# VectorE's evictions of the second half's Gram tiles of block 0, placed between the compares for block 1

## The chip, the cores and the metric

The kernel runs on one core of one Trainium2 chip. What is measured is the device time of one execution in microseconds (us), and the median of several executions is compared. The core's engines work in parallel, each through its own queue in order, and wait for each other by semaphores: TensorE (PE: matmuls and transposes), VectorE (DVE), ScalarE (ACT), GpSimd (POOL: here it issues the gathers) and SyncE (SP: it issues the other DMAs).

## What is computed

The reference is the interaction tower of a recommendation model: 26 embedding rows for each of 2048 samples, the products of all pairs of the 27 vectors, and three layers. Cut to what matters:

```python
e = jnp.stack([tbl_0[ids[:, 0]], ..., tbl_25[ids[:, 25]]], axis=1)   # (2048, 26, 128)
T = jnp.concatenate([r_dense[:, None, :], e], axis=1)                # (2048, 27, 128)
Z = jnp.einsum('bnd,bmd->bnm', T, T)
z = Z[:, iu0, iu1]                                # the 351 pairs with n < m
h = jnp.concatenate([z, r_dense], axis=1)         # (2048, 479)
h = jnp.maximum(h @ W_top1 + b_top1, 0.0)         # 512
h = jnp.maximum(h @ W_top2 + b_top2, 0.0)         # 256
y = h @ W_top3                                    # (2048, 1)
```

All of it is in float32. The tables have 1,000 to 125,000 rows of 128 values.

## The kernel before

The 2048 samples go through in 8 blocks of 256 (`NB`, `BS`), each in two halves of 128 (`TB`). A block has two sources of rows. For 17 fields GpSimd issues one indirect DMA for each field and half (L359), 34 for a block and 272 in all; TensorE transposes each gathered 128 x 128 tile (L381), one transpose for one gather, in groups of four (the fifth group has one). For the 9 fields with small tables TensorE looks the rows up itself: VectorE compares the field's indices with the row numbers (`onehot_half`, L719 or L727) and so makes a one-hot matrix, and 16 matmuls (L394, eight of the table's high part and eight of its low part) multiply it with the table in SBUF. The one-hot matrices are made in units of two fields, a unit in two halves of four compares each; a ring holds two units (`RING`), so a unit's compares wait until the lookups of the unit two before are done. A block has five units (the last with one field).

The transposed and looked-up rows meet in `fieldsT`. From it TensorE makes the Gram tiles (`grams`, L408): 8 tiles a block, `m` = 0 to 7, each of 8 groups of four samples (16 matmul records in the trace), tiles 0 to 3 for the first half and 4 to 7 for the second. Tile m goes to the PSUM buffer `gram_ps[m % 2]`, so two tiles are in flight, and before tile m is made, `gram_waits` waits until tile m - 2 is evicted by both engines that evict it. A tile holds four quarters (`quad_out`): ScalarE copies quarters 1 to 3 to `gram` (L596), VectorE quarter 0 (L782). The buffer `gram` serves both halves: before tile 4 is evicted, both engines wait for `pairs_moved[0]`, the end of the nine DMAs that SP issues (L265) to bring the first half's pairs from `gram` to `pairs`.

The layers of a block are done in the next: `pairs_high` (ScalarE, L582) and `pairs_low` (VectorE, L760) split the pairs in a high and a low part, then come layer 1 (L427 to L429), 2 (L461) and 3 (L469).

Each engine's order is written out by hand. At the end of block 0 TensorE makes tiles 4 to 7 and then goes to block 1: lookup, four transposes, lookup, and so on. The first of these lookups, that of field 4 (in the third unit), needs a bank that ScalarE empties (L554) when all eight tiles of block 0 are made; the lookup of field 6 is the first to need the fourth unit. Ahead of the end of block 0 the lookups of fields 0 to 3 of block 1 are already done. VectorE has at this place the last two weight splits (L787), then the compares of block 1's third and fourth unit, four halves, then its quarter of tiles 4 to 7, and then block 1, which begins with the dense field (L743).

For block n from 1 on, TensorE does the first two groups of transposes of block n + 1 (its first half) between tiles 5 and 6 of block n, the third and fourth in one piece behind tile 7, and the fifth one lookup later. GpSimd's gathers wait only until the tile that they overwrite, of the block before, has been transposed.

Of the kernel before, what the change touches and what calls it, by code (L numbers as in the profile page):

```python
# [52 lines left out]
def dlrm_tower(nc, dense, ids, ids_t, gather_tables, onehot_tables, w1, b1, w2, b2, w3, out):  # L53
    D, B = dense.shape
    BS = 256
    NB = B // BS
# [17 lines left out]
    NH = NG // TB  # L74
# [5 lines left out]
    RING = 2  # L80
# [40 lines left out]
    with ExitStack() as ctx:  # L121
# [103 lines left out]
        def last_block(n):  # L225
            return n == NB - 1
# [13 lines left out]
        def quad_out(n, q, m):  # L240
            b = q * GR + m % NH * GT
            of = gram_ps[m % 2][FS * q:FS * q + NI, :, q * NI:(q + 1) * NI].rearrange("p g i -> p i g")
            return gram_of(n, m // NH)[:, :, b:b + GT], of
# [4 lines left out]
        def in_last(n, m):  # L248
            return last_block(n) and m >= NH
# [453 lines left out]
        def _(eng):  # L703
# [27 lines left out]
            def fields_out(n, h, g):  # L731
                if (TURNS[n][h] + g) % 2 == 1:
                    to, of = turned_to(n, h, g)
                    eng.wait_ge(turned, TURNS[n][h] + g + 1)
                    if g < 2 and n > 0:
                        eng.wait_ge(gram_made, NG * (n - 1) + NH * (h + 1))
                    eng.tensor_copy(to, of).then_inc(turned_out[1], 1)  # L737
# [25 lines left out]
            def weighted_h2(n):  # L763
                assert C2 == 2
                eng.wait_ge(bank_out, NUMBER["layer2", n, 0] + 1)
                eng.tensor_scalar(h2[:, 0, :], h2[:, 0, :], w3_sb[:, 0:1], None, ALU.mult).then_inc(h2_weighted, 1)
                eng.wait_ge(bank_out, NUMBER["layer2", n, 1] + 1)
                eng.wait_ge(h2_weighted, n + 1)
                eng.scalar_tensor_tensor(h2[:, 1, :], h2[:, 1, :], w3_sb[:, 1:2], h2[:, 0, :], ALU.mult, ALU.add)\
                   .then_inc(h2_summed, 1)  # L770

            def gram_out(n, m):
                eng.wait_ge(gram_made, NG * n + m + 1)
                if m == NH and not last_block(n):
                    eng.wait_ge(pairs_moved[0], 16 * len(MOVES) * (n + 1))
                elif m == 0 and n > 0:
                    eng.wait_ge(pairs_moved[1], 16 * len(MOVES) * n)
                elif m == 0:
                    eng.wait_ge(lo_made, NO)
                for q in LAST_DVE_QUADS if in_last(n, m) else DVE_QUADS:  # L780
                    to, of = quad_out(n, q, m)
                    eng.tensor_copy(to, of).then_inc(gram_out_dve, 1)  # L782

            def split_low(f):
                whole, hi, lo = unit(f)
                eng.wait_ge(hi_made, f + 1)
                eng.tensor_tensor(lo, whole, hi, ALU.subtract).then_inc(lo_made, 1)  # L787
# [7 lines left out]
            for n in range(NB):  # L795
# [60 lines left out]
                if n == 0:  # L856
                    for f in (NO, NO + 1):
                        split_low(f)
                    for i in range(2 * RING):
                        onehot_half(1, ahead)  # L860
                        ahead += 1
                if 0 < n < NB - 1:
                    weighted_h2(n - 1)
                for m in range(NH, EARLY_AT):
                    gram_out(n, m)
                if 0 < n < NB - 1:
                    for g in range(EARLY):
                        fields_out(n + 1, 0, g)
                for m in range(EARLY_AT, NG):
# [72 lines left out]
```

## Time and profile before

| what | value |
|---|---|
| median of 3 runs | 401.1 us (400.93 to 401.35) |
| profiled execution | 402.82 us |
| its span | 401.0 us |
| PE busy | 366.4 us (91%) |
| PEld busy | 354.2 us (88%) |
| DVE busy | 244.2 us (61%) |
| ACT busy | 177.3 us (44%) |
| POOL busy | 275.9 us (69%) |
| PE's share of the chain that ended last | 83% |

The span is the time from the first to the last record of the profiled execution; 1.82 us of its time lie around it. The granted clock of TensorE is given as a share of 2.4 GHz: 1.00 is 2.4 GHz and 0.50 is 1.2 GHz. A row of a timeline has the start, the duration from the first start to the last end of what is merged in it, the engine and line, what is written from what, and in square brackets the idle time of the engine before it and what ended it ("issue" is a wait for nothing that the profile shows).

### The profile page before, as it was taken

How to read it: one execution, taken by the hardware profiler on the slowest of the kernel's cores; microseconds unless marked ns; L12 is line 12 of the kernel's file. 1: busy time of each engine (PE TensorE's matmuls, PEld its weight loads, DVE VectorE, ACT ScalarE, POOL GpSimd, SP SyncE). 2: the span in 40 equal slices, each digit the busy share in tenths (PEclk: the TensorE clock that was granted, in tenths of full speed). 3: DMA queues.
4: the chain of work that ended last, by engine and by line, in shares of the span. 5: the costliest groups of instructions: out<-in, count | busy, mean ns of one | idle time of the engine just before them, and what ended most of it. 6: DMA issues, size and time to landing. Idle time of an engine off the chain costs nothing.

```text
span 401.0 us, 7863 instructions
## 1 busy us (share of the span) xinstructions
PE 366.4 (91%) x2976; PEld 354.2 (88%) x2976; DVE 244.2 (61%) x502; ACT 177.3 (44%) x390; POOL 275.9 (69%) x287
## 2 busy tenths in 40 slices
PE   0868993979999999999999999999999999999976
PEld 0857993979999999999999999999999999999965
DVE  4999756267628882596529782687439781752410
ACT  3551432544445452644455353544354353544422
POOL 6787777777777777777777777777777777730320
PEclk9998996799999999999999999999999999999989
DMA  7876223262222523252223523252224423210110
GB/s 265 311 257 200 55 70 115 60 194 56 66 75 68 184 54 85 61 182 66 68 71 85 173 54 88 57 194 55 70 69 110 143 58 82 67 33 2 22 20 0
DMA packets 22530, 39.55 MB, mean 99 GB/s; under 512 B 6954, under 2 KB 14415, under 8 KB 22494
## 3 DMA queue, kind: packets, MB, share of 16 engines
q0 software_dynamic: 9184, 18.00, 16.6%
q1 hardware_dynamic: 13170, 21.00, 16.4%
q8 instruction: 24, 0.39, 0.4%
q14 instruction: 12, 0.10, 0.1%
q10 hardware_dynamic: 140, 0.07, 0.1%
HBM read 35.94 MB, written 0.01 MB: 90 GB/s over the span
## 4 chain that ended last, share of the span: by engine, by line
PE 83%; ACT 6%; DMA 4%; issue 3%; DVE 2%; SPq 1%; DVEq 1%; ACTq 0%
PE layer L394 31%; PE gram_ps L408 27%; PE layer L461 6%; PE turned L381 5%; PE layer L427 3%; PE layer L429 3%; PE layer L428 3%; DMA h<-in_tables 3%; ACT fieldsT L554 2%; ACT gram L596 2%; ACT fieldsT L547 1%; DVE onehot L727 1%; DMA pairs<-rows 1%; PE layer L469 1%; DVEq L729 0%
## 5 line engine op out<-in xcount | busy, mean ns | idle before, releaser
L359 POOL DMA_INDIRECT rows<-in_table,gather_ids x272 | 269.4, 990 | 84.0 <-issue 81.1
L394 PE MATMUL layer<-onehot,table_hi 128*128 128x256 f32 x576 | 143.2, 289 | 18.5 <-DVE table_lo L787 9.9
L394 PE MATMUL layer<-onehot,table_lo 128*128 128x256 f32 x576 | 140.3, 284 | 0.0
L394 PEld LDWEIGHTS layer<-onehot,table_hi 128*128 128x128 f32 x576 | 110.5, 192 | 21.7 <-issue 18.1
L408 PE MATMUL gram_ps<-fieldsT 128*122 128x104 f32 x1024 | 121.0, 273 | 8.0 <-DVE gram L782 6.5
L408 PEld LDWEIGHTS gram_ps<-fieldsT 128*122 128x122 f32 x1024 | 117.2, 191 | 11.7 <-issue 10.9
L394 PEld LDWEIGHTS layer<-onehot,table_lo 128*128 128x128 f32 x576 | 110.7, 192 | 0.0
L719 DVE TENSOR_SCALAR onehot<-ids_all,row_number 128x513 fp32r<-128x513 int32 (+1 forms) x168 | 97.4, 646 | 6.9 <-PE layer L394 3.7
L596 ACT ACTIVATE gram<-gram_ps 26x208 f32<-26x208 f32 x180 | 60.7, 337 | 73.6 <-PE gram_ps L408 42.9
L554 ACT ACTIVATE fieldsT<-layer 128x256 f32<-128x256 f32 x70 | 43.7, 633 | 65.1 <-PE layer L394 58.6
L727 DVE TENSOR_SCALAR onehot<-ids_all,row_number 128x512 fp32r<-128x512 int32 (+1 forms) x152 | 65.2, 483 | 9.0 <-issue 3.3
L782 DVE COPY gram<-gram_ps 26x208 f32<-26x208 f32 x60 | 20.5, 358 | 78.3 <-PE gram_ps L408 46.4
L381 PE MATMUL turned<-ident,rows 128*128 128x128 f32 x272 | 40.8, 273 | 0.0
L737 DVE COPY fieldsT<-turned 128x512 f32<-128x512 f32 (+1 forms) x40 | 25.9, 648 | 23.6 <-PE turned L381 22.6
L381 PEld LDWEIGHTS turned<-ident,rows 128*128 128x128 f32 x272 | 32.0, 144 | 0.0
L461 PE MATMUL layer<-h,w_sb 128*128 128x256 f32 x128 | 28.9, 379 | 0.0
L547 ACT ACTIVATE fieldsT<-turned 128x512 f32<-128x512 f32 (+1 forms) x40 | 27.5, 687 | 2.4 <-PE turned L381 1.7
L461 PEld LDWEIGHTS layer<-h,w_sb 128*128 128x128 f32 x128 | 23.7, 190 | 2.9
L427 PE MATMUL layer<-pairs_hi,w_hi 126*128 126x256 f32 (+1 forms) x84 | 23.8, 283 | 2.5 <-DVE pairs L760 2.5
L605 ACT ACTIVATE h<-layer,b_sb 128x256 f32<-128x256 f32 x28 | 13.3, 475 | 27.5 <-PE layer L429 27.5
L429 PE MATMUL layer<-pairs_hi,w_lo 126*128 126x256 f32 (+1 forms) x84 | 23.7, 282 | 0.0
L428 PE MATMUL layer<-pairs,w_hi 126*128 126x256 f32 (+1 forms) x84 | 23.5, 280 | 0.0
(69 smaller groups left out, 207.9 us busy)
## 6 DMA issues: line engine op xcount, KB each, us to landing
ids_all<-in_ids_t SPq DMA_DIRECT2D x8, 778.5 KB
rows<-in_table,gather_ids POOLq DMA_INDIRECT x272, 2.6
ids_all<-in_ids_t SPq DMA_DIRECT2D x8, 519.0 KB, 4.5
gram<-in_tables SPq DMA_DIRECT2D x7, 512.0 KB, 5.6
h<-in_tables SPq DMA_DIRECT2D x2, 512.0 KB, 4.8
denseT<-in_dense SPq DMA_DIRECT2D x8, 128.0 KB
h<-in_w SPq DMA_DIRECT2D x4, 256.0 KB, 3.1
pairs<-gram SPq DMA_DIRECT2D x15, 39.0 KB
```

The lines of the kernel that those rows point to most:

```text
L359: eng.indirect_dma_start(rows[:, h, f, :], None, gather_tables[f], bass.IndirectOffsetOnAxis(ap=gather_ids[:, n * TB + h, f:f + 1], axis=0))\
L381: mm = eng.transpose(turned_ps[t % 2][:, at:at + P], rows[:, h, f, :], ident[:, :])
L394: mm = eng.matmul(bank(use)[:, 0:BS], part[:, f, half * HC + c, :], onehot[:, u % RING, half * HC + c, f % UNIT * BS:(f % UNIT + 1) * BS], ...
L408: mm = eng.matmul(gram_ps[m % 2][0:GM, g, 0:QUADS * NI], left, right, start=True, stop=True)
L427: eng.matmul(ps, w_hi, hi, start=(first and k == tiles[0]), stop=False)
L428: eng.matmul(ps, w_hi, lo, start=False, stop=False)
L429: mm = eng.matmul(ps, w_lo, hi, start=False, stop=(last and k == tiles[-1]))
L461: mm = eng.matmul(bank(use)[:, 0:BS], w2_sb[:, k, c * P:(c + 1) * P], h1[:, k, :], start=(k == 0), stop=(k == C1 - 1))
L554: eng.activation(fieldsT[:, :, :, NI - f].rearrange("p (h g) q -> p h q g", g=GR), layer_ps[k % 2][:, 0:BS].rearrange("p (h q g) -> p h q ...
L596: eng.activation(to, of, ACT.Copy).then_inc(gram_out_act, 1)
L719: mm = eng.tensor_scalar(onehot[:, u % RING, c, 0:ROWS_OF * row] .rearrange("p (r s) -> p r s", s=row), indices[:, :, 0:row], row_number[: ...
L727: eng.tensor_scalar(onehot[:, u % RING, c, 0:size], ids_all[:, j * PAIR:j * PAIR + size], row_number[:, c:c + 1], None, ALU.is_equal)
```

## The change

In the branch of block 0 behind `dense_parts`, VectorE's loop over four halves of compares is replaced by a loop that has these four halves with evictions between them: none before the first half, tiles 4 and 5 before the second, tile 6 before the third and tile 7 before the fourth. A `continue` then leaves block 0, and the conditions `0 < n` behind it become needless. No other engine's program is touched.

```diff
                 if n == 0:
                     for f in (NO, NO + 1):
                         split_low(f)
-                    for i in range(2 * RING):
+                    for tiles in ((), (NH, NH + 1), (NH + 2,), (NH + 3,)):
+                        for m in tiles:
+                            gram_out(0, m)
                         onehot_half(1, ahead)
                         ahead += 1
-                if 0 < n < NB - 1:
+                    continue
+                if n < NB - 1:
                     weighted_h2(n - 1)
                 for m in range(NH, EARLY_AT):
                     gram_out(n, m)
-                if 0 < n < NB - 1:
+                if n < NB - 1:
                     for g in range(EARLY):
                         fields_out(n + 1, 0, g)
                 for m in range(EARLY_AT, NG):
```

VectorE's queue of the kernel before, from the last splits of block 0 (L787) to the first work of block 1 (L743); L727 are compares, L782 the evictions of tiles 4 to 7:

```order
 L787 TENSOR_TENSOR w_lo<-h,w_hi 128x512 [waits hi_made] x2
 L727 TENSOR_SCALAR onehot<-ids_all,row_number 128x512 [waits onehot_half_used,ids_all_loaded1]
 L727 TENSOR_SCALAR onehot<-ids_all,row_number 128x512 x3
 L727 TENSOR_SCALAR onehot<-ids_all,row_number 128x512 [waits bank_made,ids_all_loaded1]
...
 L782 COPY gram<-gram_ps 26x26x8 [waits pairs_moved0,gram_made]
 L782 COPY gram<-gram_ps 26x26x8 [waits gram_made] x3
 L743 COPY fieldsT<-denseT 128x2x4x32 [waits gram_made,dense_loaded]
```

The same place of the changed kernel:

```order
 L787 TENSOR_TENSOR w_lo<-h,w_hi 128x512 [waits hi_made] x2
 L727 TENSOR_SCALAR onehot<-ids_all,row_number 128x512 [waits onehot_half_used,ids_all_loaded1]
 L727 TENSOR_SCALAR onehot<-ids_all,row_number 128x512 x3
 L782 COPY gram<-gram_ps 26x26x8 [waits pairs_moved0,gram_made]
 L782 COPY gram<-gram_ps 26x26x8 [waits gram_made]
 L727 TENSOR_SCALAR onehot<-ids_all,row_number 128x512 [waits bank_made,ids_all_loaded1]
 L727 TENSOR_SCALAR onehot<-ids_all,row_number 128x512 x3
 L782 COPY gram<-gram_ps 26x26x8 [waits gram_made]
...
 L782 COPY gram<-gram_ps 26x26x8 [waits gram_made]
...
 L743 COPY fieldsT<-denseT 128x2x4x32 [waits gram_made,dense_loaded]
```

The evictions moved up: that of tile 4, with its wait for the pair transfers, stands behind 4 compares instead of 16, tile 6's behind 8 and tile 7's behind 12; the last 4 compares now stand behind all four evictions.

## Rows read from the trace of the kernel before

**Rows 1.** Waits of TensorE, whole span: total us, times, longest:

```profile
PE layer L394 <- DVE table_lo L787: 9.9, 1, 9.9
PE gram_ps L408 <- DVE gram L782: 6.5, 1, 6.5
```

**Rows 2.** Timeline of TensorE (start us, us, what, count, idle before), 57 to 81 us:

```profile
57.65 3.63 PE L408 MATMUL gram_ps<-fieldsT 128*122 128x104 f32 x32 [0.51 <-issue]
67.83 6.79 PE L408 MATMUL gram_ps<-fieldsT 128*122 128x104 f32 x32 [6.55 <-DVE gram L782]
75.37 0.38 PE L394 MATMUL layer<-onehot,table_hi 128*128 128x256 f32 x1 [0.75 <-ACT fieldsT L554]
...
77.39 0.60 PE L381 MATMUL turned<-ident,rows 128*128 128x128 f32 x4
...
80.09 0.37 PE L394 MATMUL layer<-onehot,table_hi 128*128 128x256 f32 x1
```

**Rows 3.** Timeline of VectorE, 59 to 72 us:

```profile
59.25 1.84 DVE L727 TENSOR_SCALAR onehot<-ids_all,row_number 128x512 fp32r<-128x512 int32 x4
61.29 1.95 DVE L727 TENSOR_SCALAR onehot<-ids_all,row_number 128x512 fp32r<-128x512 int32 x4 [0.19 <-issue]
63.42 1.84 DVE L727 TENSOR_SCALAR onehot<-ids_all,row_number 128x512 fp32r<-128x512 int32 x4 [0.19 <-issue]
65.46 1.68 DVE L727 TENSOR_SCALAR onehot<-ids_all,row_number 128x512 fp32r<-128x512 int32 x4 [0.19 <-issue]
67.32 0.64 DVE L782 COPY gram<-gram_ps 26x208 f32<-26x208 f32 x2 [0.19 <-issue]
71.47 0.36 DVE L782 COPY gram<-gram_ps 26x208 f32<-26x208 f32 x1 [3.50 <-PE gram_ps L408]
```

**Rows 4.** Timeline of ScalarE, 61 to 75 us:

```profile
62.19 2.14 ACT L596 ACTIVATE gram<-gram_ps 26x208 f32<-26x208 f32 x6 [5.29 <-DMA pairs<-gram]
...
74.72 0.60 ACT L554 ACTIVATE fieldsT<-layer 128x256 f32<-128x256 f32 x1 [2.19 <-PE gram_ps L408]
```

**Rows 5.** Stretches of TensorE: us, busy (records), granted clock, DMA share, GB/s:

```profile
34.50:36.50 2.00, 0.08 (x1) 1.00 0.78 262
...
37.00:40.00 3.00, 3.00 (x16) 0.50 0.84 274
...
63.00:64.00 1.00, 0.00 (x0) 1.00 0.92 326
64.00:65.00 1.00, 0.00 (x0) 0.56 0.71 234
65.00:68.00 3.00, 0.17 (x1) 0.50 0.14 40
68.00:74.00 6.00, 6.00 (x30) 0.50 0.21 55
...
89.50:92.00 2.50, 2.47 (x21) 1.00 0.28 96
```

**Rows 6.** Timeline of TensorE at 36 to 41 and at 89 us:

```profile
36.54 0.36 PE L394 MATMUL layer<-onehot,table_hi 128*128 128x256 f32 x1 [1.97 <-issue]
...
39.87 0.89 PE L381 MATMUL turned<-ident,rows 128*128 128x128 f32 x5
...
89.53 0.36 PE L427 MATMUL layer<-pairs_hi,w_hi 126*128 126x256 f32 x1 [2.48 <-DVE pairs L760]
```

**Rows 7.** The gathers (L359) of 0 to 113.5 us; last row, of 107 to 114:

```profile
L359 POOL DMA_INDIRECT rows<-in_table,gather_ids x84: 941/947/2058, 2.8 to 113.0; - x84
...
  issue: 24.7, 81
...
DMA to landing us min/median/max: 2.4/2.9/6.4
...
DMA to landing us min/median/max: 2.6/3.1/3.6
```

**Rows 8.** The transposes (L381) of 0 to 120.5 us, and their timeline there:

```profile
L381 PE MATMUL turned<-ident,rows x84: 270/272/415, 15.2 to 120.3; 128*128 128x128 f32 x84
...
119.54 1.03 PE L381 MATMUL turned<-ident,rows 128*128 128x128 f32 x8
```

**Rows 9.** Block 3: the gathers (L359) of 0 to 157 us and the transposes:

```profile
L359 POOL DMA_INDIRECT rows<-in_table,gather_ids x118: 941/947/2058, 2.8 to 156.9; - x118
...
164.20 1.04 PE L381 MATMUL turned<-ident,rows 128*128 128x128 f32 x8
```

## The prediction

> **What bounds the kernel now.** I read the waits of TensorE over the whole span first: the few idle spells of TensorE are listed there with what ended them. TensorE is busy for 366.4 of 401.0 us, so only its own waits and its clock can give time back. The longest wait is 9.9 us at the start, for the first table's low part; the second is one wait of 6.5 us of the Gram matmuls (L408) for VectorE's eviction (L782) [rows 1]. The change is aimed at this one. The timelines of the three engines at this place show why it is there. TensorE finishes tiles 4 and 5 of block 0 at 57.65 + 3.63 = 61.28 and begins tile 6 at 67.83, after 6.55 us of idleness [rows 2]. Tile 6 goes to the PSUM buffer of tile 4, so it needs tile 4 evicted by both engines. ScalarE's two tiles (six activations) start at 62.19, when the pair transfers have landed, and take 2.14 us, so its quarters of tile 4 are out at 62.19 + 1.07 = 63.26 [rows 4]. VectorE meanwhile makes 16 compares in four groups of four from 59.25 to 67.13 and copies tile 4 only at 67.32 to 67.68 [rows 3]; TensorE resumes 0.15 us later. Then a second cost shows: the 32 matmuls of tiles 6 and 7 take 6.79 us, where the 32 of tiles 4 and 5 took 3.63 [rows 2]. The table by stretches says that the granted clock went from 1.00 (2.4 GHz) to 0.50 (1.2 GHz) during the idle spell and stayed there from 65 to past 74 us [rows 5].
>
> **The change, part by part.**
> *VectorE's order.* It adds and removes no instruction; the same 16 compares and 4 copies run in another order. The first group of four ends at 59.25 + 1.84 = 61.09. VectorE then waits for the pair transfers, which ended ScalarE's wait at 62.19 [rows 4]. The two copies take 0.64 [rows 3], so tile 4 is out by 62.55 and both by 62.83. ScalarE, at 63.26, is now the last: TensorE begins tile 6 at 63.26 + 0.15 = 63.41 and not at 67.83, 4.42 us sooner.
> *Tiles 6 and 7.* Behind that, the two tiles cost 3.63 at 2.4 GHz and 6.79 at 1.2 GHz [rows 2]. Tile 5 is out of ScalarE at 64.33, before tile 7 can begin, at either clock. The first lookup matmul of block 1 starts 75.37 - 74.62 = 0.75 us behind tile 7, through ScalarE's copy at 74.72 [rows 2, 4]; that link stays. So it starts at 63.41 + 3.63 + 0.75 = 67.79 in the best case (7.58 us sooner) and at 63.41 + 6.79 + 0.75 = 70.95 in the worst (4.42 sooner). In the trace the clock falls within 64 to 65 us, that is about 3 us after TensorE went idle [rows 5]; with work from 63.41 on the idle spell is 2.13 us. Spells of this length went both ways: behind 1.97 us at 34.5 to 36.5 the clock was 0.50, behind 2.48 us before 89.53 it was 1.00 [rows 5, 6]. I take something between the two ends, about 6 us sooner, and need no better, as the gathers below show.
> *The clock rule.* The Trainium skill (TensorE: Matmul & The Clock Gate, Part 1: The HAM clock gate) says that the throttled state is the default and that only activity releases it. By that rule alone each idle spell would be followed by slow work, and the place would give 4.42 us and not 7.58; the trace agrees for two of the three spells named and not for the third.
> *What is queued behind the new waits on VectorE.* The last three groups of compares now stand behind copies that wait for the transfers and for tiles 6 and 7. From 62.83: a group with its gap 1.95 + 0.19 to 64.97; tile 6 is made at 63.41 + 1.82 = 65.23 and copied in 0.36 to 65.59; a group (0.19 + 1.84) to 67.62; tile 7, made at 67.04, copied to 67.98; the last group (0.19 + 1.68) to 69.85. The lookups that need the fourth unit start two steps behind the first lookup: 80.09 - 75.37 = 4.72 us [rows 2], so at 67.79 + 4.72 = 72.51. Cover 2.7 us; at the low clock both sides move together. So the delayed compares cost nothing. Without this cover each us of lateness would cost TensorE one. ScalarE's and SP's queues keep their order, and the second set of pair transfers, issued when tile 7 is out, moves with it.
> *The gathers.* GpSimd's queue is passed by nothing, and it does not follow TensorE: its gathers start every 1.25 us, and of the 84 idle spells before the first 84 gathers 81 are "issue" [rows 7]. So gather times stay put when TensorE moves ahead, and TensorE can only gain what it has in hand over them. The scarcest place is the fourth group of transposes of block 2's first half. A block has 34 gathers and 34 transposes, and this group ends with transpose 2 x 34 + 16 = 84. The 84th transpose starts at 120.3 [rows 8]; the 84th gather starts at 113.0 [rows 7]. From issue to landing a gather takes 2.4 us at least and 2.9 as the median of these 84; of the six around it, 2.6 at least, 3.1 median and 3.6 at most [rows 7]. I take 2.85, near the one median and short of the other, and 0.15 for the release: TensorE cannot pass this point before 113.0 + 2.85 + 0.15 = 116.0, which is 4.3 us sooner than 120.3. With 2.4 and 3.6 it is 4.7 and 3.5. The shift that arrives, 4.42 to 7.58, is at least as large as 4.3, and the rest of it turns into a new wait of TensorE of 0.1 to 3.3 us here, in pieces of about 1.25 us between transposes. The same count in block 3: the 118th gather starts at 156.9 and its group of transposes at 164.20 [rows 9], with its last some 0.76 later, as in block 2; 164.96 - 156.9 - 2.85 = 5.2 us in hand, more than 4.3. A block takes TensorE 164.96 - 120.3 = 44.7 us there and the gathers 156.9 - 113.0 = 43.9, so each later block has more in hand than the last, and nothing takes the 4.3 away.
> *Sum.* The profiled execution took 402.82 us, 401.0 of them span. 4.3 less is a span of 396.7. The median of the runs, 401.1, is 1.7 under the profiled execution; with the same difference the forecast is **396.8 us**.
>
> **The rivals.**
> *The gathers' wait costs the clock (faster, but less).* The new wait before transpose 84 is up to 3.3 us long, and the 6.55 us spell and the one of 1.97 us both ended in slow work [rows 5]. Price: a lookup of 16 matmuls at 1.2 GHz takes 3.33 us (36.54 to 39.87) and one at 2.4 GHz 2.02 [rows 2, 6], so 1.3 for a short slow stretch; the long stretch in rows 2 cost 6.79 - 3.63 = 3.2. Nothing later hides it. Gain 4.3 less 1.3 to 3.2: 398.1 to 400.0 us. For it: the spell can be as long as or longer than one that did it. Against it: if TensorE is slow already at tiles 6 and 7, or behind the wait that ends at 89.53 [rows 6], less arrives here and the wait shrinks to a us or two; a slow stretch ahead of this point is paid out of time that the gathers would take anyway.
> *The gathers don't hold TensorE.* If a gather lands much sooner than its median, or the count is off, up to 7.6 us stay: 393.5 to 396.0. Against it: the count of 84 to 84 in the rows.
> *Another wait takes the place at once.* If TensorE's tile 6 waits for something that the old wait covered (ScalarE slowed by VectorE's copies from the same buffers, say), the gain could vanish: 400.3 to 401.9. Against it: ScalarE's six activations ran at 62.19 in any case, and in other tiles the two engines evict side by side as a rule.
> *Slower.* The mechanism is the clock once more, behind the new wait in block 2: each us of work at 1.2 GHz costs half a us, so 4.3 us of gain are eaten after 8.6 us of slow work, and the kernel is slower by a measurable amount (0.8 us) after 10.2: above 401.9 us. The longest slow stretch of the trace has 6.8 us of work in it, which speaks against it.
>
> **How the numbers follow.** Forecast of 4.3 (3.5 to 4.7): 0.56. Gathers' wait with a slow stretch: 0.24. Gathers don't hold: 0.09. Nothing gained: 0.07. Slower: 0.04. The range of 395.9 to 400.0 holds the first two, 0.80, with little of the third. A measurement of this kernel can tell about 0.2% (0.8 us) from no change: faster by more 0.89, within it 0.07, slower 0.04.
>
> **What would show it.** Right: TensorE's wait at 61.28 ends near 63.4, on ScalarE; VectorE's copies of tiles 4 and 5 stand at about 62.2; the first lookup of block 1 starts between 67.8 and 71.0; TensorE waits in block 2 before transpose 84, released by a gather, near 116.0, and from there on all of TensorE's rows stand some 4.3 us ahead; gathers start when they did. Wrong: no wait for gathers in block 2 and a shift of over 5 us; a stretch with clock 0.50 after 116 us; VectorE's fourth unit later than the lookup that needs it; or gathers that have moved.

## The result and the profile after

| | before | changed | |
|---|---|---|---|
| median of 10 runs each | 401.88 us (400.93 to 403.49) | 400.10 us (399.81 to 401.35) | ratio 0.9956, 95% interval 0.9938 to 0.9973 |
| profiled execution | 402.82 us | 400.00 us | |
| its span | 401.0 us | 398.2 us | |

The kernel became faster, by 0.44% or 1.8 us in the medians and by 2.8 us between the two profiled executions. The forecast was 4.3 us and 396.8 us; the measured time lies 0.1 us above the range of 395.9 to 400.0. The three runs of before that were known had a lower median (401.1) than the ten of the comparison (401.88).

The wait at which the change is aimed is gone as foreseen. TensorE's timeline of the changed kernel (columns as in rows 2), answering to [rows 2]:

```profile
57.47 3.63 PE L408 MATMUL gram_ps<-fieldsT 128*122 128x104 f32 x32 [0.52 <-issue]
63.06 5.31 PE L408 MATMUL gram_ps<-fieldsT 128*122 128x104 f32 x32 [1.97 <-ACT gram L596]
69.14 0.38 PE L394 MATMUL layer<-onehot,table_hi 128*128 128x256 f32 x1 [0.77 <-ACT fieldsT L554]
...
83.29 0.36 PE L427 MATMUL layer<-pairs_hi,w_hi 126*128 126x256 f32 x1 [2.48 <-DVE pairs L760]
```

TensorE resumes at 63.06, ScalarE being the last, and the first lookup of block 1 starts at 69.14 and not at 75.37: 6.2 us sooner, between the two ends of 4.42 and 7.58. Its clock over the stretches (columns as in rows 5), answering to [rows 5]:

```profile
63.00:64.00 1.00, 0.94 (x9) 1.00 1.00 371
64.00:67.00 3.00, 3.00 (x18) 0.53 0.32 87
67.00:68.00 1.00, 1.00 (x9) 0.71 0.00 0
68.00:84.00 16.00, 12.75 (x107) 1.00 0.45 141
84.00:85.00 1.00, 1.00 (x10) 0.82 0.30 74
85.00:88.00 3.00, 3.00 (x16) 0.50 0.19 44
```

The clock still went to 1.2 GHz after the shorter idle spell, for some 3.4 us, and again behind the wait of 2.48 us, where it had stayed at 2.4 GHz before. So of the 6.2 us that TensorE is ahead at 69.14, 4.7 are left at block 1's next transposes (90.59 us, before 95.32). Then come the new waits for gathers. TensorE's timeline at the end of block 1 and in block 2:

```profile
106.75 1.50 PE L381 MATMUL turned<-ident,rows 128*128 128x128 f32 x7
108.46 0.33 PE L381 MATMUL turned<-ident,rows 128*128 128x128 f32 x1 [0.21 <-DMA rows<-in_table,gather_ids]
...
112.41 3.56 PE L408 MATMUL gram_ps<-fieldsT 128*122 128x104 f32 x32
115.80 1.23 PE L381 MATMUL turned<-ident,rows 128*128 128x128 f32 x7
117.94 0.33 PE L381 MATMUL turned<-ident,rows 128*128 128x128 f32 x1 [0.91 <-DMA rows<-in_table,gather_ids]
```

The gain goes in two steps. The first eight transposes for block 2 (106.75) still start 4.7 us sooner than before (111.48), but they take 1 us longer, with gathers landing between them, so that the 32 Gram matmuls behind them are only 3.7 us ahead (112.41, before 116.15). Of the next eight, the last, number 84, waits 0.91 us for its gather, at the place that the prediction named, but it starts at 117.94 and not at 116.0. Before, it stood at 120.3 [rows 8]. From here on TensorE is 2.4 us ahead and not 4.3. The page of the changed kernel has a new term in the chain that ended last:

```profile
PE 71%; POOL 12%; issue 6%; ACT 5%; DMA 4%; SPq 1%; DVE 0%; ACTq 0%
```

Why the gather is late is seen in GpSimd's timeline from the 46th gather on, where before the rule was 0.95 us a gather and 0.30 between two:

```profile
64.52 0.95 POOL L359 DMA_INDIRECT rows<-in_table,gather_ids  x1 [0.30 <-issue]
65.77 2.02 POOL L359 DMA_INDIRECT rows<-in_table,gather_ids  x1 [0.30 <-issue]
68.10 2.38 POOL L359 DMA_INDIRECT rows<-in_table,gather_ids  x1 [0.30 <-issue]
70.79 0.94 POOL L359 DMA_INDIRECT rows<-in_table,gather_ids  x1 [0.31 <-issue]
...
77.04 1.61 POOL L359 DMA_INDIRECT rows<-in_table,gather_ids  x1 [0.30 <-issue]
```

and beside it VectorE's, answering to [rows 3]:

```profile
61.96 0.64 DVE L782 COPY gram<-gram_ps 26x208 f32<-26x208 f32 x2 [1.05 <-DMA pairs<-gram]
62.53 1.93 DVE L727 TENSOR_SCALAR onehot<-ids_all,row_number 128x512 fp32r<-128x512 int32 x4
65.72 0.36 DVE L782 COPY gram<-gram_ps 26x208 f32<-26x208 f32 x1 [1.26 <-PE gram_ps L408]
66.02 1.66 DVE L727 TENSOR_SCALAR onehot<-ids_all,row_number 128x512 fp32r<-128x512 int32 x4
68.41 0.36 DVE L782 COPY gram<-gram_ps 26x208 f32<-26x208 f32 x1 [0.74 <-PE gram_ps L408]
68.70 1.66 DVE L727 TENSOR_SCALAR onehot<-ids_all,row_number 128x512 fp32r<-128x512 int32 x4
```

The 47th gather ends at 67.79, the compares beside it at 67.68; the 48th ends at 70.48, the compares at 70.36. Both gathers end 0.11 to 0.12 us behind a group of four compares. Counted from the first, the 49th gather starts at 70.79 where it had started at 68.81 before, the 55th at 78.95 for 76.35, and the 84th at 115.39 for 113.03: 2.36 us later. It lands by 117.94, 2.55 us after its start.

### The profile page after: what moved, and what is told of

Same layout as the page of the kernel before. It is cut to its first block, busy times and chain, and to the rows that moved or that the text cites. A ratio compares the mean times of both kernels' runs of the same rounds, so it can differ in the third digit from the quotient of the medians.

```text
span 398.2 us, 7863 instructions
## 1 busy us (share of the span) xinstructions
PE 367.1 (92%) x2976; PEld 354.2 (89%) x2976; DVE 244.0 (61%) x502; ACT 177.4 (45%) x390; POOL 278.2 (70%) x287
## 4 chain that ended last, share of the span: by engine, by line
PE 71%; POOL 12%; issue 6%; ACT 5%; DMA 4%; SPq 1%; DVE 0%; ACTq 0%
PE layer L394 28%; PE gram_ps L408 22%; POOL rows L359 12%; PE layer L461 5%; PE turned L381 4%; PE layer L427 3%; PE layer L429 3%; PE layer L428 3%; DMA h<-in_tables 3%; ACT fieldsT L554 2%; ACT gram L596 1%; DMA pairs<-rows 1%; ACT fieldsT L547 1%; PE layer L469 1%; DMA rows<-in_table,gather_ids 1%
## 5 line engine op out<-in xcount | busy, mean ns | idle before, releaser
L359 POOL DMA_INDIRECT rows<-in_table,gather_ids x272 | 271.6, 999 | 84.1 <-issue 80.8
L408 PE MATMUL gram_ps<-fieldsT 128*122 128x104 f32 x1024 | 119.5, 271 | 3.3 <-ACT gram L596 2.0
L408 PEld LDWEIGHTS gram_ps<-fieldsT 128*122 128x122 f32 x1024 | 115.7, 189 | 7.0 <-issue 4.2
L727 DVE TENSOR_SCALAR onehot<-ids_all,row_number 128x512 fp32r<-128x512 int32 (+1 forms) x152 | 65.2, 483 | 8.3 <-DMA ids_all<-in_ids_t 3.1
L782 DVE COPY gram<-gram_ps 26x208 f32<-26x208 f32 x60 | 20.5, 358 | 75.7 <-PE gram_ps L408 42.3
L381 PE MATMUL turned<-ident,rows 128*128 128x128 f32 x272 | 42.0, 275 | 1.3 <-DMA rows<-in_table,gather_ids 1.1
L381 PEld LDWEIGHTS turned<-ident,rows 128*128 128x128 f32 x272 | 32.3, 144 | 2.4 <-DMA rows<-in_table,gather_ids 2.4
```

Source lines behind the costliest of these rows:

```text
L359: eng.indirect_dma_start(rows[:, h, f, :], None, gather_tables[f], bass.IndirectOffsetOnAxis(ap=gather_ids[:, n * TB + h, f:f + 1], axis=0))\
L381: mm = eng.transpose(turned_ps[t % 2][:, at:at + P], rows[:, h, f, :], ident[:, :])
L408: mm = eng.matmul(gram_ps[m % 2][0:GM, g, 0:QUADS * NI], left, right, start=True, stop=True)
L727: eng.tensor_scalar(onehot[:, u % RING, c, 0:size], ids_all[:, j * PAIR:j * PAIR + size], row_number[:, c:c + 1], None, ALU.is_equal)
```

## The experiments

Two theories stood against each other on the late gathers: **A**, VectorE's compares keep GpSimd from going on; **B**, DMA traffic at other times does. Two more on what sets the time: **C**, TensorE meets the 84th gather in block 2 and nothing else takes the gain; **D**, the gain was lost elsewhere. Each batch ran on one chip beside the kernel before, whose medians were 402.10 (first four kernels), 401.45 (next four) and 401.32 us (last four). Every gather time below comes from one profiled execution of each kernel; the medians come from all of its executions.

### Draining in the middle of the fourth unit's groups

```diff
-                        if n > 0 and j == APART_UNITS and c % HC == HC // 2:
+                        if (n > 0 and j == APART_UNITS or n == 1 and j == APART_UNITS + 1) and c % HC == HC // 2:
                             eng.drain()
```

> The changed kernel with one line more: VectorE also drains in the middle of each group of four compares of block 1's fourth unit, as it does in the third unit. Theory A (VectorE's fast compares, L727, keep GpSimd's gathers from going on; the 47th and 48th gather took 2.02 and 2.38 us against 0.95 as a rule, and TensorE meets the late 84th gather in block 2): a gather can be held for at most half a group, some 0.8 us, so the 47th and 48th together are 0.7 to 2 us shorter and the span falls from 398.2 to between 396.3 and 397.6. Theory B (the gathers are held by DMA traffic, the weight and pair transfers that now run at other times): the two gathers stay at 2 us or more and the span stays at 398.2. Both: the fourth unit is ready 0.2 to 0.6 us later, inside its cover of over 2 us.

Measured: median 398.65 us (6 runs), ratio 0.9917 (0.9895 to 0.9939), span 397.2. GpSimd's timeline:

```profile
65.64 1.48 POOL L359 DMA_INDIRECT rows<-in_table,gather_ids  x1 [0.30 <-issue]
67.43 0.95 POOL L359 DMA_INDIRECT rows<-in_table,gather_ids  x1 [0.31 <-issue]
68.68 1.57 POOL L359 DMA_INDIRECT rows<-in_table,gather_ids  x1 [0.30 <-issue]
```

The two long gathers have 0.53 and 0.62 us too much instead of 1.07 and 1.43. One pause of VectorE in each group, and 1.35 us of hold are gone; the 84th gather starts 1.2 us sooner than in the changed kernel (114.19). That is as A has it, and not as B. (The second long gather is here the 49th, as the groups stand elsewhere against the gathers.) The time alone would not show it: the interval of this kernel touches that of the changed one.

### The fourth unit compared in the other form

```diff
-    return n > 0 and (j < APART_UNITS or UNIT * (j + 1) > ONEHOTS[n])
+    return n > 0 and (j < APART_UNITS or UNIT * (j + 1) > ONEHOTS[n] or (n == 1 and j == APART_UNITS + 1))
```

> The changed kernel with block 1's fourth unit compared in the form with rows of 171 indices (L719, four compares in 2.69 us) in place of rows of 512 (L727, 1.66 us). Theory A (the fast form of the compares keeps GpSimd waiting): the 47th and 48th gather take about 0.95 us, the 84th gather starts near 113.0 and not at 115.4, TensorE passes it near 115.6 to 116.0, and the span is 395.7 to 396.3. Theory B (DMA traffic holds the gathers): gathers as in the changed kernel, span 398.2. If the slower compares are late for the lookup that needs them (cover about 1.9 us by the trace), the span would be longer than that by the lateness.

Measured: median 398.54 us (7 runs), ratio 0.9917 (0.9896 to 0.9937), span of the profiled execution 394.0. The groups of compares take 2.69 us, and GpSimd's timeline beside them, from the 46th gather on:

```profile
64.63 0.94 POOL L359 DMA_INDIRECT rows<-in_table,gather_ids  x1 [0.30 <-issue]
65.87 0.94 POOL L359 DMA_INDIRECT rows<-in_table,gather_ids  x1 [0.30 <-issue]
67.12 0.94 POOL L359 DMA_INDIRECT rows<-in_table,gather_ids  x1 [0.30 <-issue]
68.37 0.94 POOL L359 DMA_INDIRECT rows<-in_table,gather_ids  x1 [0.30 <-issue]
```

The compares write as many elements (513 for 512), for longer, the program's DMAs are the same, and no gather is held beside them any more. In this execution the whole place lies some 1.1 us sooner than in the changed kernel's, so the chance is left that the gathers merely met it otherwise. Two later profiles close that: with both units in the other form VectorE's copies of tiles 4 and 5 start at 61.62 and 61.97 us, beside 61.96 in the changed kernel, and every gather that starts beside the four groups takes 0.94 or 0.95 us. So it is the form of the compare, one row of 512 in 0.4 to 0.5 us or three rows of 171 in 0.67, that decides whether GpSimd is held: A is shown, and B has no part in these two gathers. The 84th gather starts at 112.70 and its transpose at 115.32. The profiled span (394.0) is shorter than the expected 395.7 to 396.3, mostly because TensorE's clock stayed at 2.4 GHz in the tail, where the others lose 1.7 us; the other six runs of this kernel had spans of 395.7 to 397.2.

### Four gathers left out, in the changed kernel and in that before

```diff
+        def left_out(n, h, f):
+            return n == 1 and h == 1 and 3 * FG <= f < 4 * FG
...
                     for f in range(GATHERS[n]):
+                        if left_out(n, h, f):
+                            continue
```

(The counts for which TensorE waits are lowered to match. Four gathers of block 1 are left out, so the result is not that of the whole computation.)

> The changed kernel with four gathers left out, those of fields 12 to 15 of block 1's second half, so that the transposes there take the rows of block 0: every later gather starts 5.0 us sooner. Theory C (TensorE is held in block 2 by the 84th gather and by nothing else): it passes that place without a wait, all 6.2 us that it is ahead in block 1 stay, and the span is 394.5 to 395.2. Theory D (the gain was lost elsewhere, the wait of 0.9 us in block 2 being incidental): the span changes by the 1.1 us of that wait at most, 397.1 or more.

> The kernel before with the same four gathers left out. Theory C: TensorE has 4 us in hand over the gathers there, so nothing changes: span 401.0, within 0.4 us, times as those of the kernel before. Theory D, that gathers hold TensorE in ways that the list of its waits does not show, or that the work left out is itself worth time: over 1 us faster.

Measured: changed kernel with the cut, span 394.6, median 397.28 us (4 runs), ratio 0.9888 (0.9856 to 0.9921), and no wait at the 84th transpose. Kernel before with the cut, median 401.47 us (10 runs), ratio 0.9992 (0.9976 to 1.0009). Fewer gathers are worth nothing to the kernel before and some 2.7 us more to the changed one (ratio 0.9888 beside 0.9956). C holds and D falls. The profile of the changed kernel with the cut owes a part of its short span to the clock, which stayed at 2.4 GHz behind an idle spell of 2.01 us, so that tiles 6 and 7 took 3.66 us.

The span of the second profile, 399.2, is not the expected 401.0. The difference lies ahead of the change. In both profiles an idle spell of 1.97 us ends at 36.5 us; behind it the granted clock from 37 to 40 us was 0.50 in the profile of before [rows 5] and 1.00 in this one, and this one's tiles 4 and 5 of block 0 start at 56.18 and not at 57.65 (L413 is here L408):

```profile
37.00:40.00 3.00, 2.62 (x23) 1.00 0.84 278
...
56.18 3.63 PE L413 MATMUL gram_ps<-fieldsT 128*122 128x104 f32 x32 [0.51 <-issue]
```

The transpose that is number 84 in the kernel before starts here at 118.5 us and not at 120.3. The gathers do not come sooner for such a start: in the five profiles that have it and all gathers, the 46th starts at 64.46 to 64.63, before at 64.54. So such an execution has less in hand over the gathers.

### The changed kernel again

> The changed kernel once more, unaltered, to stand beside the others on the same chip and to see how much its times spread. Both theories: a median of 399.8 to 400.5 us against about 402 for the kernel before, and, if the 84th gather sets the time of block 2 (theory C), a spread narrower than the 401.1 to 403.3 of the kernel before, since a stretch of slow clock ahead of block 2 is paid out of the wait for the gather.

Measured: median 399.84 us (11 runs, 398.28 to 401.70), ratio 0.9948 (0.9926 to 0.9970); span 398.0, the 47th and 48th gather 2.09 and 2.32 us, the 84th transpose at 117.84. The median and the profile repeat. The narrow spread that was expected does not: it is 3.4 us wide.

### Only tiles 4 and 5 early

```diff
-                    for tiles in ((), (NH, NH + 1), (NH + 2,), (NH + 3,)):
+                    for tiles in ((), (NH, NH + 1), (), ()):
                         for m in tiles:
                             gram_out(0, m)
                         onehot_half(1, ahead)
                         ahead += 1
+                    for m in (NH + 2, NH + 3):
+                        gram_out(0, m)
```

> Only the first part of the change: VectorE evicts tiles 4 and 5 behind the first group of compares, and tiles 6 and 7 behind the last group, as before. TensorE's tiles 6 and 7 need only tiles 4 and 5 evicted. Theory A: TensorE resumes at 63.1 as in the changed kernel; the compares of the fourth unit run without gaps from about 64.7 to 68.3, and the 84th gather is late only as far as they hold GpSimd, which depends on where in a group a gather starts: between 113.0 and 115.4, and the time goes with it, 398.5 to 400.3 us. Rival E (the gain needs tiles 6 and 7 evicted early, as the second pair transfers wait for them): those transfers start with ScalarE's tile 7 at 70.2 in either kernel, so by theory A nothing is lost; by the rival they come late and the time is 401 or more.

Measured: median 397.38 us (6 runs, 397.20 to 398.29), ratio 0.9898 (0.9878 to 0.9918): 4.1 us faster than the kernel before on the same chip, and 2.5 us faster than the whole change. VectorE's timeline:

```profile
61.22 1.93 DVE L727 TENSOR_SCALAR onehot<-ids_all,row_number 128x512 fp32r<-128x512 int32 x4
63.34 1.85 DVE L727 TENSOR_SCALAR onehot<-ids_all,row_number 128x512 fp32r<-128x512 int32 x4 [0.19 <-issue]
65.38 1.68 DVE L727 TENSOR_SCALAR onehot<-ids_all,row_number 128x512 fp32r<-128x512 int32 x4 [0.19 <-issue]
67.17 0.64 DVE L782 COPY gram<-gram_ps 26x208 f32<-26x208 f32 x2
```

and GpSimd's, the 46th and 47th gather:

```profile
64.46 1.15 POOL L359 DMA_INDIRECT rows<-in_table,gather_ids  x1 [0.31 <-issue]
65.91 1.26 POOL L359 DMA_INDIRECT rows<-in_table,gather_ids  x1 [0.30 <-issue]
```

The fast form is in use here, the groups stand as they did in the kernel before, and these two gathers lose 0.5 us in all and not 2.5. The median is below the expected 398.5 to 400.3: the expectation had the gathers held more. Rival E falls: tiles 6 and 7 may be evicted late. Most of the gain comes from the first half of the change, and the second half takes part of it back. That it does so by where it puts the compares against the gathers is read from one profile of each.

### Both units in the other form

```diff
-    return n > 0 and (j < APART_UNITS or UNIT * (j + 1) > ONEHOTS[n])
+    return n > 0 and (n == 1 or j < APART_UNITS or UNIT * (j + 1) > ONEHOTS[n])
```

> The changed kernel with block 1's third and fourth unit both compared in the form with rows of 171 (L719, 2.69 us a group), where the run before had only the fourth so. Theory A: the gathers that took 1.33 to 1.42 us in the third unit's compares also take 0.95, so the 84th gather starts another 0.4 to 0.8 us sooner than there (112.7), at 111.9 to 112.4, and the median is 0.3 to 0.8 us under that run's 398.5. Theory B (DMA traffic): gathers as with the fourth unit alone. The first group ends at about 61.8, just ahead of the pair transfers' end at 61.95, so TensorE's resume does not move.

Measured: median 397.14 us (6 runs), ratio 0.9886 (0.9864 to 0.9909), not to be told apart from the kernel with only tiles 4 and 5 early (397.38), and with it the fastest of all kernels that compute the whole result: 4.3 us under the kernel before, 2.7 under the changed one. All gathers from the 42nd to the 54th take 0.94 or 0.95 us. But the 84th starts at 112.63 and no sooner than with one unit in this form, since the 55th took 2.16 us:

```profile
74.99 2.16 POOL L359 DMA_INDIRECT rows<-in_table,gather_ids  x1 [0.30 <-issue]
```

VectorE ran the two splits of the first-layer weights beside it:

```profile
75.05 1.28 DVE L787 TENSOR_TENSOR w_lo<-h,w_hi 128x512 fp32r<-128x512 f32 x2
```

The gather ends at 77.15, 0.82 us behind the splits' end. The same is seen elsewhere: in eleven of the twelve profiles with all gathers, those of before and changed among them, a gather beside this pair of splits (1.02 to 2.16 us long) ends 0.81 to 0.83 us behind their end. So the splits hold a gather too, in another way than the compares (0.11 to 0.12 us); the expectation had left them out. In the twelfth profile the gather started 0.07 us ahead of the splits and was not held.

### The kernel before, TensorE kept busy in its wait

```diff
+            def keep_busy(times):
+                for i in range(times):
+                    left = fieldsT[:, i, :, :].rearrange("p q f -> p (q f)")[:, 1:1 + GM]
+                    right = fieldsT[:, i, :, :].rearrange("p q f -> p (q f)")[:, 0:QUADS * NI]
+                    eng.matmul(turned_ps[0][0:GM, 0:QUADS * NI], left, right, start=True, stop=True)
...
                 grams(n, range(LAYER3_AT, EARLY_AT))
+                if n == 0:
+                    keep_busy(28)
```

> The kernel before with 28 matmuls more on TensorE between tiles 5 and 6 of block 0, whose result nothing reads: they fill some 6.0 of the 6.55 us in which it waits for VectorE. The wait's end does not move. This measures the clock's price alone: if the idle spell is what sends the clock to 1.2 GHz, tiles 6 and 7 take 3.6 us and not 5.3 to 6.8, and the span falls by 1.7 to 3.2 us, with TensorE still behind the gathers in block 2, so that all of it stays. If the clock has another cause, tiles 6 and 7 stay slow and the span does not change.

Measured: median 398.70 us (6 runs), ratio 0.9934 (0.9910 to 0.9959), span 396.3. TensorE's timeline:

```profile
66.34 3.63 PE L408 MATMUL gram_ps<-fieldsT 128*122 128x104 f32 x32 [0.61 <-DVE gram L790]
```

The idle spell is what sends the clock down; without it tiles 6 and 7 take 3.63 us, and 2.75 us of the median go. More than the changed kernel gained in all was thus to be had by the clock alone. It may not be the whole price: in this profile TensorE has come up to the gathers as well, with the 84th transpose at 115.89, 2.53 us behind the start of its gather, where the expectation had it still behind them.

### The changed kernels, TensorE kept busy in the wait that is left

The same edit with `keep_busy(8)`, in the changed kernel, in that with both units in the other form, and in that with only tiles 4 and 5 early; and, as a control, the kernel before with both units in the other form.

> The changed kernel with 8 matmuls more on TensorE between tiles 5 and 6 of block 0, whose result nothing reads; they fill 1.7 of the 2.0 us in which it waits for ScalarE. Theory C (block 2's 84th gather sets the time): tiles 6 and 7 take 3.6 us in place of 5.3, TensorE comes to block 2 1.7 us sooner and waits 1.7 us longer for the gather, which lands near 117.9 as before; the span stays within 0.4 us of 398.2. Rival: the clock is the bound, and the 1.7 us come out of the time (span 396.5), as 3.1 us of price did when the kernel before was kept busy in the same way.

> The changed kernel with the third and fourth unit of block 1 in the form with rows of 171, and the same 8 matmuls. Theory C: the 84th gather sets the time here too, so the median is that of the all-odd run without the matmuls, 397.1 us, within 0.5. Rival (clock): 395.4.

> Only tiles 4 and 5 evicted early, with the same 8 matmuls. In that run without them TensorE waited just 0.16 us for its gather in block 2, after two slow stretches, at 63 and at 83 us. Theory C: filling the spell takes the first stretch away, and what is won turns into wait for the gather; the median stays at 397.4, within 0.4, with the spread narrower. Rival (clock): 395.7.

> The kernel before with block 1's third and fourth unit in the form with rows of 171. Theory A + C: the gathers are not held, the 84th starts some 0.7 us sooner, but TensorE is not bound by it; VectorE's 16 compares in front of tile 4's eviction take 10.8 us and not 7.9, so TensorE resumes 2.8 to 3.0 us later and the kernel is slower by that: median 404.2 to 404.9. Rival (unheld gathers are worth time by themselves): slower by less than 2 us.

| kernel | median, us | ratio (interval) | profiled span |
|---|---|---|---|
| changed, busy | 400.01 | 0.9958 (0.9941 to 0.9975) | 399.1 |
| both units in the other form, busy | 398.23 | 0.9907 (0.9880 to 0.9933) | 394.6 |
| tiles 4 and 5 only, busy | 399.14 | 0.9940 (0.9919 to 0.9961) | 397.0 |
| before, both units in the other form | 404.06 | 1.0058 (1.0031 to 1.0085) | 402.3 |

In the first, the first lookup of block 1 starts at 66.24 and not at 69.14, and the time is the same as without (the span is 0.9 us above the expected 398.2, by the clock of the tail). The gain turns into wait for gathers, as C has it, and first into a wait that C did not name: at the end of block 1's own transposes.

```profile
95.11 0.33 PE L381 MATMUL turned<-ident,rows 128*128 128x128 f32 x1 [0.75 <-DMA rows<-in_table,gather_ids]
96.32 0.33 PE L381 MATMUL turned<-ident,rows 128*128 128x128 f32 x1 [0.88 <-DMA rows<-in_table,gather_ids]
...
98.00:99.00 1.00, 1.00 (x6) 0.50 0.15 29
```

At 87.60 this kernel is still 3.0 us ahead of the changed one (90.59). It waits 1.6 us for two gathers, the granted clock falls to 0.50 behind them, and its next transposes start at 107.50, 0.75 us behind the changed kernel's 106.75. Here waits for gathers were followed by the slow clock. VectorE's timeline of this kernel (here L735 is the compare and L790 the eviction) and GpSimd's:

```profile
64.11 1.66 DVE L735 TENSOR_SCALAR onehot<-ids_all,row_number 128x512 fp32r<-128x512 int32 x4
65.88 0.36 DVE L790 COPY gram<-gram_ps 26x208 f32<-26x208 f32 x1
66.17 1.66 DVE L735 TENSOR_SCALAR onehot<-ids_all,row_number 128x512 fp32r<-128x512 int32 x4
```

```profile
64.54 3.41 POOL L359 DMA_INDIRECT rows<-in_table,gather_ids  x1 [0.31 <-issue]
```

With tile 7 made sooner, its eviction follows the third group at once and the last group follows the eviction at once, so that one gather is held through both groups, to 67.95, 0.12 behind the end of the second. The kernel with tiles 4 and 5 only came out 1.9 us slower with the busy matmuls than without (2.2 us under the kernel before on its chip, where it was 4.1), outside what was expected, and its profile has the 53rd gather at 1.95 us beside the splits (it ends 0.82 us behind them) and the 84th at 113.98 for 112.85. The kernel with both units in the other form was 1.2 us slower in the same sense (3.1 us under the kernel before, where it was 4.3), though its profiled execution has the 84th gather earliest of all, at 111.62; what its other runs did is not seen, and that stays open. The control was slower by 2.7 us, about as expected (2.8 to 3.0): the fast form is right for the kernel before, which waits for VectorE and not for the gathers. Its 84th gather, expected 0.7 us sooner, stood at 113.07 beside 113.03.

### The profiles side by side

| kernel | 84th gather starts | its transpose | span | span less transpose |
|---|---|---|---|---|
| before | 113.03 | 120.3 | 401.0 | 280.7 |
| changed | 115.39 | 117.94 | 398.2 | 280.3 |
| changed, again | 115.25 | 117.84 | 398.0 | 280.2 |
| drain in the fourth unit | 114.19 | 117.06 | 397.2 | 280.1 |
| fourth unit in the other form | 112.70 | 115.32 | 394.0 | 278.7 |
| tiles 4 and 5 only | 112.85 | 115.34 | 395.6 | 280.3 |
| both units in the other form | 112.63 | 115.18 | 395.4 | 280.2 |
| changed, busy | 115.09 | 117.65 | 399.1 | 281.5 |
| both units, busy | 111.62 | 114.27 | 394.6 | 280.3 |
| tiles 4 and 5 only, busy | 113.98 | 116.65 | 397.0 | 280.4 |
| before, busy | 113.36 | 115.89 | 396.3 | 280.4 |
| before, both units in the other form | 113.07 | 123.25 | 402.3 | 279.1 |

(The two kernels with the cut are not in it, as their gathers are numbered otherwise.) In all rows but the first and the last the transpose stands 2.5 to 2.9 us behind the start of its gather. Behind it these ten profiles show 280.1 to 280.4 us in eight; the two others differ by the clock of the tail, which did not fall in one (1.6 us less) and was slow for longer in the other (1.2 more). So the start of one gather and the clock of the tail give the span of every one of these ten profiled executions. The other executions of each kernel were not profiled, and the medians follow the profiles only in part.

## Why the prediction was wrong

*What bounds the kernel, VectorE's order:* right. TensorE resumed at 63.06 (63.41 foreseen), behind ScalarE; the two copies stood at 61.96; the fourth unit was ready at 70.36 (69.85) and the lookup that needs it did not wait.

*Tiles 6 and 7:* right. 5.31 us, between 3.63 and 6.79, and 6.2 us ahead at the first lookup (4.42 to 7.58, about 6 taken). That what is above the gathers' limit is worth nothing bore out: 2.9 us more at this place, with TensorE kept busy, left the median as it was.

*The gathers:* here the prediction failed. Its place, its count and its rule were right: TensorE can gain what it has in hand over the 84th gather. The step that failed is the sentence that GpSimd "does not follow TensorE" and that "gather times stay put". The 84th gather started at 115.39 and not at 113.0. The gathers hardly wait for TensorE (0.6 us in two spells up to the 84th), but they can be held by VectorE, and VectorE's compares are what the change moves. Worked again with the measured start and landing, 115.39 + 2.55 = 117.94, the term is 120.3 - 117.94 = 2.4 us in place of 4.3; a further 0.4 us came behind it, to the 2.8 between the two spans. The gathers of 1.41, 1.16, 1.15 and 1.26 us beside VectorE's work in the trace of before (at 58.84, 61.82, 64.54 and 65.99 us), and the longest of 2058 ns in the very row that the prediction read [rows 7], would have shown it. Where the compares did not hold the gathers, with both units in the other form, the gain in the medians was 4.3 us, and with only tiles 4 and 5 moved, 4.1. That this is the forecast's size is in part luck, as the base of the forecast was off too.

A rule that speaks of it is in the Trainium skill (SBUF — State Buffer, SBUF: two separate sides): VectorE in a fast mode that uses two ports and GpSimd take the same pair of ports as an exclusive lock, for a whole instruction. The Trainium skill says there too (SBUF — State Buffer, A bandwidth-pool intuition that's wrong (but worth ruling out)) that a DMA whose descriptors GpSimd writes, beside a copy on VectorE, is blocked until VectorE's end and some 115 ns more. The traces agree with that figure for the compares: the held gathers end 0.11 and 0.12 us behind them. They differ in the rest: one gather was held not through an instruction but through a group of four, and once through two groups (3.41 us), and behind the splits the figure is 0.82 us; the measurement decides. That the compares are in such a mode, and that it is this port, no run here shows; the runs show that the form of the compare decides it, and that one pause in a group shortens it.

*The sum:* it was made against the profiled execution of before, and the difference was carried over to the median. That execution (402.82) lies 0.9 us above the median of ten (401.88), one of the slower of a kernel whose times spread over 2.6 us, and the changed kernel's lies at its median. So of the 4.3 us forecast, 1.5 are missing between the profiles (4.3 - 2.8), by the gathers, and 1.0 more between the medians (2.8 - 1.8), by the choice of the execution that the sum started from; the three runs known had put the baseline at 401.1.

The sum's last step was wrong in kind too. A limit set by the gathers is a point in time and not a gain: by the prediction's own terms it gives 116.0 + 280.7 = 396.7 us of span and 398.5 with the 1.8 around it, whichever execution of before one starts from. Taking off 1.7 us more, for a median below the profiled execution, supposes that a faster execution is ahead at this point too. The two profiled executions of before (one with the cut) differ by TensorE's clock at 37 to 40 us, which moves TensorE and not the gathers: 4.3 us were in hand where the 84th transpose stood at 120.3, and 2.5 where it stood at 118.5. Against 398.5 the measured 400.1 is 1.6 us long, which is the late gather (117.94 for 116.0) less the 0.4 won behind it. That the ten times of before, five of 400.9 to 401.4 and five of 402.4 to 403.5, are parted by this stretch of the clock fits the two profiles; the others were not seen.

*The rivals:* that the gathers' wait costs the clock did not come about in the changed kernel; the longest wait was 0.91 us, the clock stayed at 2.4 GHz there, and the time came out close to that rival's all the same, for another reason. It came about in the changed kernel with TensorE kept busy, where 1.6 us of such waits in block 1 were followed by the slow clock. The gathers did hold TensorE, no other wait took the place at once, and the kernel did not become slower. What the prediction said would show it wrong, "gathers that have moved", is what the trace showed.

## What to carry to other kernels

When a wait is shortened, look for the next resource that TensorE will catch up with, count what is in hand over it, and then ask whether the edit itself moves that resource: here work of VectorE was moved past an engine that it can hold. Such a limit is a point in time: add what follows it, and do not subtract a gain from a median. Two versions are faster than the whole change (ratios 0.9898 and 0.9886, the changed kernel's 0.9948 beside them): evict only the two tiles that TensorE waits for, or give the compares that run beside gathers the slower form that does not hold GpSimd. And take the baseline from more than three runs where times spread by half a per cent, and see in two profiles of the same kernel where it is that they part.

## What the runs showed that was not expected

- The compares with rows of 512, in 0.4 to 0.5 us each, hold a gather for up to 2.47 us beyond its 0.94 (3.41 us, two groups with an eviction between them); with rows of 171 and 0.67 us each, not at all.
- Groups of compares with a pause of 0.19 us between them held the gathers beside them by 0.2 and 0.3 us; with a short eviction in place of the pause the hold ran through both groups, in one profile with all gathers and in that of the changed kernel with the cut.
- The two splits at L787 (1.28 us) hold a gather as well, and it ends 0.81 to 0.83 us behind them in eleven profiles. Which gather is held, and for how long, depends on how it falls against VectorE's work, so a few tenths of a us elsewhere, such as a stretch of slow clock, can move the total by one to two us. This would explain why the changed kernel's times spread by 3.4 us; no run settles it.
- An idle spell of 2.0 us ahead of tile 6 was followed by 1.2 GHz for 3.4 us in the changed kernel and by 2.4 GHz in that with both units in the other form (2.01 us). The spell of 1.97 us in block 0 and that of 2.48 us in block 1 went both ways too, in different executions; the first alone moved TensorE by 1.5 us. In the kernel before, what the clock took was worth 2.75 us of the median.
